# Two depthwise-separable quantized convolutions: the order of ScalarE's work at the head of a pass of the second stage

### What does this kernel compute?

```python
def fake_quant(x, bits):
    qmax = float(2 ** (bits - 1) - 1)
    scale = jnp.maximum(jnp.max(jnp.abs(x)) / qmax, 1e-08)
    return jnp.clip(jnp.round(x / scale), -qmax - 1.0, qmax) * scale

y = qconv(x, w1, b1, groups=128, pad=1)   # 3x3 depthwise
y = qconv(y, p1, pb1, groups=1, pad=0)    # 1x1
y = jax.nn.relu(y)
y = qconv(y, w2, b2, groups=128, pad=1)   # 3x3 depthwise
y = qconv(y, p2, pb2, groups=1, pad=0)    # 1x1
return jax.nn.relu(y) + x
```

### What was edited?

At each step ACT now empties the step's banks first; at the first step of a pass it quantizes the third block of x after that.

```diff
             def act_step2(i, k, first=False):
+                evac(i, k, 4 * (k % 2), NT, stage1, p2_conv, p2_stored, 16, p2_stats, 1, p2_evac)
+
                 if k % PASS1 == 0:
                     quant2(i, BPP * (k // PASS1) + 2)
-                evac(i, k, 4 * (k % 2), NT, stage1, p2_conv, p2_stored, 16, p2_stats, 1, p2_evac)
                 if k % SPC == 0:
                     if k:
                         store1(i, k // SPC - 1)
```

### What does the profiler show before the change?

One profiled execution on the slowest core, in us unless ns is written; L12 is line 12 of the kernel. 1 busy time (PEld: TensorE's weight loads), 2 busy tenths in 40 slices (PEclk: granted clock), 3 DMA queues, 4 the chain that ended last, 5 costly groups with the idle time before them and its releaser, 6 DMA issues.

```text
span 2736.9 us, 106712 instructions
## 1 busy us (share of the span) xinstructions
PE 1403.0 (51%) x48482; PEld 826.6 (30%) x48482; DVE 1949.8 (71%) x1471; ACT 1413.4 (52%) x995; POOL 101.8 (4%) x175
## 2 busy tenths in 40 slices
PE   0000048777777577777888888872322322322232
PEld 0000036555555322225555555551101100110010
DVE  8999969777786799977888888886444444444444
ACT  0000037666666488877888888873333333333332
POOL 0000011111110000000000000000000000000000
PEclk9999999999998799999999999996556565555655
DMA  9999979999999488876888888897999999999999
GB/s 395 425 425 425 425 322 413 427 408 405 408 404 399 174 287 289 287 265 179 246 246 248 246 245 249 247 296 305 430 430 429 429 430 430 429 430 429 430 429 403
DMA packets 147632, 972.75 MB, mean 355 GB/s; under 512 B 12944, under 2 KB 13200, under 8 KB 86928
## 3 DMA queue, kind: packets, MB, share of 16 engines
q1 hardware_dynamic: 126864, 745.85, 72.7%
q10 hardware_dynamic: 20736, 226.50, 19.6%
HBM read 670.31 MB, written 301.99 MB: 355 GB/s over the span
## 4 chain that ended last, share of the span: by engine, by line
DMA 53%; PE 21%; ACT 12%; DVE 7%; issue 6%; SPq 1%; DVEq 0%; ACTq 0%; POOL 0%
DMA arena<-x 26%; DMA arena<-ints 24%; PE psum L904 14%; ACT arena L735 8%; DVE arena L704 3%; PE psum L891 2%; DMA out<-arena 2%; DVE col L487 2%; PE psum L949 2%; ACT arena L787 2%; ACT arena L749 2%; PE psum L944 2%; PE psum L945 2%; DVE arena L577 0%; PE psum L915 0%
## 5 line engine op out<-in xcount | busy, mean ns | idle before, releaser
L915 PE MATMUL psum<-arena,pw_mat 128*128 128x384 f16 x1536 | 402.6, 403 | 652.1 <-DVE arena L620 553.9
L891 PE MATMUL psum<-arena,diag_pair 32*64 32x384 f16 x18432 | 432.2, 342 | 487.3 <-DVE arena L505 377.2
L735 ACT ACTIVATE arena<-psum 128x1536 int16<-128x1536 f32 (+1 forms) x384 | 492.3, 1289 | 256.1 <-PE psum L891 136.2
L847 ACT ACTIVATE arena<-psum,col 128x1536 f32<-128x1536 f32 x192 | 301.2, 1628 | 563.8 <-PE psum L915 503.6
L891 PEld LDWEIGHTS psum<-arena,diag_pair 32*64 32x64 f16 x18432 | 303.1, 110 | 616.2 <-issue 410.2
L904 PE MATMUL psum<-arena,diag 32*32 32x384 f16 x27648 | 367.5, 328 | 92.0 <-ACT arena L735 79.5
L915 PEld LDWEIGHTS psum<-arena,pw_mat 128*128 128x128 f16 x1536 | 144.7, 113 | 876.7 <-issue 708.8
L620 DVE TENSOR_SCALAR arena<-arena,col 128x6144 int16<-128x6144 int16 x48 | 90.2, 1880 | 440.5 <-DMA arena<-ints 440.5
L904 PEld LDWEIGHTS psum<-arena,diag 32*32 32x32 f16 x27648 | 302.4, 88 | 183.8 <-issue 163.5
L487 DVE TENSOR_REDUCE col<-arena 128x1 f32<-128x3072 f32 x96 | 321.8, 3353 | 29.6 <-DMA arena<-x 29.1
L704 DVE TENSOR_TENSOR arena<-arena 128x3072 f32<-128x3072 f32 x96 | 317.9, 3352 | 14.3 <-ACT arena L847 14.3
(11 more groups left out here) (81 smaller groups left out, 705.5 us busy)
## 6 DMA issues: line engine op xcount, KB each, us to landing
arena<-x SPq DMA_DIRECT2D x282, 1536.0 KB, 29.2
arena<-ints SPq DMA_DIRECT2D x144, 1536.0 KB, 10.8
out<-arena ACTq DMA_DIRECT2D x96, 1536.0 KB, 14.6
ints<-arena ACTq DMA_DIRECT2D x48, 1536.0 KB, 11.8
ints<-arena SPq DMA_DIRECT2D x192, 384.0 KB, 6.0
pww<-pw_w SPq DMA_DIRECT2D x1, 128.0 KB, 2.1
eye_sb<-eyes SPq DMA_DIRECT2D x1, 80.0 KB, 2.0
dwwq<-dw_q SPq DMA_DIRECT2D x1, 45.0 KB, 2.1
```

The lines of the kernel that those rows point to most:

```text
L735: nc.scalar.activation(dst, psum[:, bank:bank + banks, 0:TE], ACT.Copy, scale=BITS_ONE).then_inc(evacuated, 1)
L847: nc.scalar.activation(dst, src, ACT.Relu, bias=obias, scale=oscale).then_inc(p5_relu, 1)
L891: last = nc.tensor.matmul(dst.rearrange("p (r w) -> p r w", w=W), diag_pair[i * QUAD:(i + 1) * QUAD, 3 * m + kw, :], four_apart(img1_f16, ...
L915: last = nc.tensor.matmul(psum[:, bank + j, 0:TE], pw_mat[:, v, :], src, start=True, stop=True)
```

### How fast was the old version?

| | before |
|---|---|
| median of 3 runs | 2732.5 us (2730.87 to 2737.52) |
| the profiled execution's own time | 2738.66 us |
| its span in the trace | 2736.9 us |
| PE busy | 1403.0 us, 51% |
| DVE busy | 1949.8 us, 71% |
| ACT busy | 1413.4 us, 52% |
| DMA | 972.75 MB, mean 355 GB/s |

### What was predicted before the run?

The prediction took the DMA engines to set stage 2's pace, with about 46 us of gaps. Taking 25 us of these gave 2732.5 - 25 = 2707.5 us, forecast as 2708 us, between 2692 and 2734.

### Faster or slower?

Change in run time: +0.39%.

The kernel with the change took 2744.83 us (median of 16 runs, 2740.07 to 2748.98), before it took 2734.65 us (16 runs): a ratio of 1.0039, 95% interval 1.003 to 1.0048. It is about 10 us slower, where 25 us less were forecast. The profiled execution with the change took 2740.07 us, the fastest of its 16, and the one before 2738.66 us, so the two traces show only part of the difference: the last block of x has landed at 919.7 us of the span where it had landed at 914.4 us, and the first evaluation of stage 3 (DVE L584) starts at 957.7 us instead of 954.4 us.

What follows compares the result with a forecast made beforehand.

Steps and rivals of the forecast that it cites:

- The gain that was looked for: Stage 2: a little over half of 46 us of DMA gaps (2.9 us per pair of passes) saved, 25 us.
- The dip that the prediction pointed to: Stage 2, DMA busy share down to 0.50 at 612 to 615 us; it should mostly close.
- PE's part: Late pass: PE runs the third step at about 627.5 us, starts the fourth at about 631.7 us, 3.6 us earlier.
- DVE's: Behind a late pass: DVE quantizes the next first block about 6 us earlier, and loads of x follow that much earlier.
- The early pass's loss: Early pass: third block's quantization and next load wait for one PE step and one eviction, 3.65 us lost.
- the way to 2748 us: Rival: the early pass's later load feeds the dip, about 1 us more in 16 pairs; slower by over 0.3% given 0.12.

### Why was the prediction wrong?

In what follows a late pass is every second pass of stage 2, in which ACT has to wait for the third block of x; the pass ahead of it is the early one, and the two are a pair.

**The gain that was looked for did not exist.** The prediction read the mean busy share of the DMA engines, 0.92 over the 570 us of stage 2, as 46 us of gaps, 2.9 us in each pair of passes, and took 25 us of them as its gain. That is the step that failed, for two reasons.

The first is where the gaps lie. In the first 36 us of the stage the share was 0.61, and once the last loads had been issued it was 0.55 for 15 us and 0.32 for 30 us, which makes 41 us; in the 455 us from 430 to 885 us it was 0.99, which leaves 5 us. The dip that the prediction pointed to lasts about 2 us and comes in every second pair only (at 611.7, 682.2 and 753.9 us).

The second is that the share is a mean over 16 engines. In the trace before, the last of a block's 16 landings came 19.9 us after the middle one, and the last but one only 0.6 us after it (the last 54 of the stage's 96 blocks). So one engine is far behind, and the other fifteen run dry now and then, as x is loaded into six slots and a slot is loaded again only when its block has landed in full and has been quantized. When one of these loads was issued, the block ahead of it was still at least 20 us from its last landing. The engine that lags, and by this reading sets the pace, thus had a queue at every one of these loads, and the gaps belonged to engines for which nobody waited; in 6.2 of these 455 us at most one packet of 12 KB was under way. This is read from the trace. No run relieved the slow engine, so that it alone bounds the stage is argued and not shown.

The change did close gaps: at most four of the 16 engines were moving a packet during 7.4 of the 455 us before, and during 3.8 us with it. In its trace that bought nothing, because a packet took 481 ns on average instead of 473 ns, and 404 GB/s were moved instead of 410.

The Trainium skill's page "DMA: Bandwidth & Descriptors", section "Latency and other measured facts", says that DMA engines 7 and 15 are usually slower than the others in traces, and ties this, as a guess, to DMAs issued from GpSimd. This case agrees that a single engine can lag (19.9 us), but its DMAs are issued from SP and ACT; the trace doesn't number the engines. Leaving one share out of every sixth load, by a split into 120 and 8 partitions, put another engine ahead and did not take the lag away (25.9 us).

**PE's part was right, DVE's was half right.** The fourth step of a late pass was to start 3.6 us earlier and started 3.7 us earlier (4.34 us after ACT begins on the late block, where the third step had started; before, the fourth began 8.0 us after it). DVE was to be about 6 us earlier and was 3.4 us earlier (4.63 us after ACT instead of 8.02 us), because the block that it then wants has only just landed: its waits for x rose from 26.3 to 101.8 us while its waits for PE fell from 105.5 to 29.7 us.

**The early pass's loss was no loss.** The prediction charged 3.65 us in every early pass, and named this later load as the way to 2748 us. With the new order in the early passes alone the kernel took 2735.88 us, 0.9998 of before, though the third block's quantization there ended 2.1 us later. That the measured 2744.83 us lies near 2748 us is chance.

**What made it slower: the loads behind late passes were issued earlier.** With the new order in late passes alone the kernel took 2746.76 us (1.0041), all of the cost. With the change in full and only the loads into the two slots that DVE frees behind a late pass held back to about their old times, it took 2737.77 us (1.0010 of before, against 1.0039 for the change, though on another chip), although DVE kept its early time; with DVE's quantization itself held back it took 2739.34 us (1.0015), and the same hold in the old order cost nothing (1.0005). So moving these loads forward, which the prediction counted as the gain, costs 0.24 to 0.29 of the 0.39 points.

In the traces this goes with a longer lag: fifteen engines deliver earlier, the sixteenth doesn't. The two slow kernels (the change, and its late passes alone) have a lag of 23.1 and 23.0 us; the five others, those with holds included, 18.5 to 20.2 us. A pair of passes takes 36.36 and 36.32 us in the slow two and 35.52 to 35.92 us in the others; this depends somewhat on the block from which one counts, and as a mean over twelve such blocks it is 36.34 and 36.10 us against 35.52 to 35.86 us. The bytes moved don't separate them: from 430 to 885 us they are 404 GB/s with the change, 407 with its late passes alone and 407 to 410 in the others. The 0.66 us of a pair between the change and before make 5.3 us in 8 pairs, which is what the two profiled executions differ by at the end of the loads (919.7 and 914.4 us). The timed difference is 10 us, and the traces don't show the other half. They are weak evidence here: with the late passes alone stage 3 starts no later in the trace than before (953.8 and 954.4 us), and in that of the old order with DVE held, which is timed as fast as before, it starts at 957.1 us, as with the change (957.7 us). The cause rests on the timed medians.

**What stays open.** Why earlier loads cost time. Packets that take longer are not enough of an answer: from 430 to 885 us a 12 KB packet takes 473 ns on average before and 481 ns with the change, but 478 ns with the loads held and 480 ns in the old order with DVE held. I had taken the cost for packets of 600 ns and more at the moments when the fifteen engines start again. Of the 12 KB load packets from 430 to 900 us 3.2% were that long before, 6.6% with the change, 5.4% with its late passes alone and 3.4% with the loads held; but they were 5.4% in the old order with DVE held as well, so they don't separate the slow kernels from the others. The cost isn't in proportion either: with the late passes alone DVE has quantized the first block behind a late pass 2.0 us earlier than before, with the change in full 3.5 us earlier, and both cost 0.4%. The last 0.10 to 0.15% that the holds leave are not assigned.

### What carries over to other kernels?

A DMA share below 1 is no reserve until two things have been looked at: in which stretches of the stage it is below 1, and the landings of single loads, sixteen shares per load, as the load is done with the last. Here it stood at 0.99 in 455 of the stage's 570 us, and one engine had a queue at every load of the stage's later part: work that freed buffers sooner bought nothing, and an earlier load cost time. Test that by holding the load alone. An idle engine in front of a wait for x was worth nothing here, and its order was free to choose in the other half of the passes, where the same reorder measured 0.9998.

### What did the runs show of the hardware?

One of the 16 DMA engines falls behind in stage 2: before the change, the last landing was 0.7 us behind the middle one in stage 1, which only loads, 2.4 us at 406 us of the span, 18 us at 564 us and 14 to 27 us from there on. In the last stage, with loads and stores at 430 GB/s over some 800 us, it grew to about 6 us only. What the stages differ in that makes the engine lag is not shown.

In stage 1 nearly all packets of 12 KB take 460 to 472 ns. In a pair of passes of stage 2 six loads and three stores of 1536 KB make 72 such packets for each engine, if they are shared evenly; an engine that never pauses then has 496 ns for each in the 35.70 us before and 505 ns in the 36.36 us with the change. This is an estimate; the median packet of the steady part took 460 ns in both.

A load split into 120 and 8 partitions, one in six, made the whole kernel 2.85% slower, and the slow packets were not confined to that block: between 600 and 900 us a fifth of all load packets took 600 ns or more, against 5.1% before.
